# A four-layer decoder on eight cores: the interleaving of two batches on each engine is laid out anew

### What does this kernel compute?

```python
x = x + _L0_attn_ref(_layernorm(x, axis=-1), ...)              # windows of 64, 16 heads, causal
x = x + _L0_xattn_ref(_layernorm(x, axis=-1), ctx_1024, ...)   # 16 heads, 64 keys
x = x + _L0_ffn_ref(_layernorm(x, axis=-1), ...)               # 16 experts of width 256
x = x + _L1_attn_ref(...)
x = x + _L1_xattn_ref(..., ctx_1024, ...)
x = x + _L1_ffn_ref(...)                                       # quantized, width 512
x = x + _L2_attn_ref(...)                                      # 16 heads, 256 keys
x = x + _L2_xattn_ref(..., ctx_1024, ...)
x = x + _L2_ffn_ref(...)                                       # 8 experts of width 512, 2 chosen
x = x + _L3_attn_ref(...)                                      # 16 heads, 256 keys
x = x + _L3_xattn_ref(..., ctx_1024, ...)
x = x + _L3_ffn_ref(...)
```

### What does the change do?

Only the four strings of `ORDER` are replaced. Their lengths are 573 (tensor), 474 (vector), 483 (scalar) and 95 (gpsimd) turns before.

```diff
--- before.py
+++ after.py
@@ -1678,29 +1678,29 @@
 END = "end"
 ORDER = dict(
     tensor=(
-        "0000001000110001010000100000110011011011111000001101010100101100100101101000100101011011011110011011"
-        "1100101001010101101010100101001001001001111011111100100100000010001000011011000110100101010111101100"
-        "1110111011010101010011100010000110101000101011100010010010101100101010101101100111000101000011010110"
-        "1101100101011101100100011110000111011000101101100000010111100000111111100010000111010111001001000110"
-        "1100101011000110100110111000011101000011000110101100001101000111101011001101100110111101101111011001"
-        "1001001001010100111001011100100100100111011011110111010101011011011001111"
+        "0010000000100011001000001001010011010110011101011011001000101000110101100100011001011011011101011101"
+        "1010101001010011101011000101010001001001111011111000110100000010010000110001110011100001010111011010"
+        "1111100111011001011001100100000110011001001100010110010001001110101001011011110001110100000101100101"
+        "1101110001011011101000101011010000011010011100000100000101010110111100010111101111000101100110101101"
+        "0100011100001001101001100100011011010110001010110100111001001011011011101100101010111101101111011100"
+        "1010000101010011111010011000100010101101011011101111001101011011011001111"
     ),
     vector=(
-        "2002022000211000000000112101210011110011110012002001001000000101012001111111011111101101000002011000"
-        "1110111010011110001001001100111001001000110100000000011101111101011111110101010000001010101111010101"
-        "0100000100011000000010101001110001010011101101100110000110100110100001111001010110100001111111111100"
-        "0101101111100011010101011011110000110100100000001110011000100011000110101110010101010001101111110111"
-        "11111111000000010010101100000001110111111111110100001101110100110120101011"
+        "2000222000210110000000001212101011101011110012002100100000001001012011111110011111011100010001010001"
+        "1101101100111100010110001001111000010001100001000000111011110101111111120101000010001101001111011001"
+        "0010001000001000100100100010100101010110111011110110010001100101000101101001000111100100111111110101"
+        "0001010101111100100111110001001001211000110111000101001000010100110000111101100000100111011111111111"
+        "11110111100000001000110101000000111011111011111110000110110110100111111000"
     ),
     scalar=(
-        "0010000010011101000000100010001010011110110010101111101000100000110010110011011011101011011001110100"
-        "0011010010001111101001110010000010111101000010001100011101010011110101011011000011010010010010100001"
-        "1101100100110100010001101010101110111101011100110100101001101010101110000111001000001011001100101101"
-        "1100001010010101010101101111000101000111111101111011110000000000000100010001100101000100110010011011"
-        "01011111111101111111110011000001101101101111001000000011101101110110111101001110110"
+        "0000001011001100000001100110000111001011110110000111100001100100010011010011001111110010110101110100"
+        "1100001010101011101101100000100011101010010110000010011011000111111100011010000110110100001010100011"
+        "0101001010111000000100111110011011111101101100010100101001100110101010100011100000010010100000000001"
+        "1100111100111111010111011010101010010111110111101111111000000000000010000000001101110011100001000110"
+        "11111111011011111111101101000001100111110111000010000011110101111110011100101101110"
     ),
     gpsimd=(
-        "01001100021010010211102201011022120100212200221201101111100001120101001101100101100100210110110"
+        "00011001120211201001100222221120001012210120000121010111120011110001011000010102101011100111100"
     ))
```

### Where does the old version spend its time?

One profiled execution on the slowest core, in us unless ns is written; L12 is line 12 of the kernel. 1 busy time (PEld: TensorE's weight loads), 2 busy tenths in 40 slices (PEclk: granted clock), 3 DMA queues, 4 the chain that ended last, 5 costly groups with the idle time before them and its releaser, 6 DMA issues.

```text
span 414.4 us, 6470 instructions; the slowest of 8 cores (402.0 to 414.4 us)
## 1 busy us (share of the span) xinstructions
PE 346.2 (84%) x2537; PEld 233.9 (56%) x2537; DVE 234.7 (57%) x657; ACT 184.6 (45%) x429; POOL 36.7 (9%) x57
## 2 busy tenths in 40 slices
PE   3988868998869888787678999999999678797875
PEld 2554435373747546443327689899897433245554
DVE  7585378564466544668797754211226795037636
ACT  3212423524433243588665458464424145453421
POOL 3003020002040031000000000000000000000011
PEclk9999977899885655875557888999999767599755
DMA  7999300000000046000000000000000000000000
GB/s 172 324 343 317 128 2 1 2 2 0 2 0 2 2 160 250 0 2 0 0 0 2 0 0 2 2 0 2 0 2 1 2 0 2 0 2 2 0 2 26
DMA packets 4367, 18.15 MB, mean 44 GB/s; under 512 B 1392, under 2 KB 2672, under 8 KB 3952
## 3 DMA queue, kind: packets, MB, share of 16 engines
q1 hardware_dynamic: 4336, 17.74, 13.2%
HBM read 17.47 MB, written 0.26 MB: 43 GB/s over the span
## 4 chain that ended last, share of the span: by engine, by line
PE 65%; DVE 19%; ACT 10%; issue 4%; POOL 2%; POOLq 0%; DVEq 0%; ACTq 0%
PE ps L1473 7%; PE ps L1460 7%; PE ps L544 5%; PE ps L528 3%; PE ps L496 2%; ACT e L712 2%; ACT e L581 2%; PE ps L932 2%; PE ps L1262 2%; PE ps L341 2%; PE ps L1282 2%; DVE negm L624 2%; PE ps L1291 2%; PE ps L244 2%; PE ps L410 2%
## 5 line engine op out<-in xcount | busy, mean ns | idle before, releaser
L175 POOL TENSOR_TENSOR rstd<-mv,neg_half 128x2 f32<-128x2 f32 x24 | 16.8, 699 | 359.1 <-DVE mv L147 311.2
L624 DVE TENSOR_REDUCE negm<-ps 128x8 f32<-128x512 f32 (+2 forms) x48 | 37.6, 817 | 3.0 <-PE ps L499 1.1
L1460 PE MATMUL ps<-weights_sb,scratch 128*128 128x128 f32 x256 | 33.6, 282 | 1.1 <-DVE x_sb L1537 1.1
L1460 PEld LDWEIGHTS ps<-weights_sb,scratch 128*128 128x128 f32 x256 | 32.2, 194 | 2.3 <-DVE x_sb L1537 1.6
L1501 ACT ACTIVATE scratch<-ps,weights_sb 128x256 f32<-128x256 f32 x64 | 25.1, 484 | 16.2 <-PE ps L1473 16.2
L1473 PE MATMUL ps<-xnT,weights_sb 128*128 128x256 f32 x128 | 32.2, 396 | 0.0
L528 PE MATMUL ps<-operands 32*64 32x256 f16 (+2 forms) x192 | 24.7, 335 | 7.1 <-ACT e L581 2.5
L712 ACT ACTIVATE e<-ps,negm 128x256 f32<-128x256 f32 x64 | 27.8, 486 | 2.0 <-DVE negm L728 1.8
L258 ACT ACTIVATE xnT<-ps 128x256 f32<-128x256 f32 x22 | 8.5, 386 | 44.2 <-PE ps L244 44.1
L581 ACT ACTIVATE e<-ps 128x512 f32<-128x512 f32 (+1 forms) x40 | 20.0, 534 | 17.4 <-PE ps L544 7.3
L244 PE MATMUL ps<-weights_sb,xn 128*128 128x128 f32 x48 | 13.2, 367 | 16.5 <-DVE xn L161 14.6
(11 more groups left out here) (341 smaller groups left out, 758.3 us busy)
## 6 DMA issues: line engine op xcount, KB each, us to landing
weights_sb<-in_weights SPq DMA_DIRECT2D x1, 6536.0 KB, 27.4
weights_sb<-in_weights SPq DMA_DIRECT2D x1, 4116.0 KB, 13.5
weights_sb<-in_weights SPq DMA_DIRECT2D x1, 1890.0 KB, 31.4
weights_sb<-in_weights SPq DMA_DIRECT2D x6, 257.5 KB, 8.8
weights_sb<-in_raw SPq DMA_DIRECT2D x1, 706.0 KB, 7.9
heads<-in_heads SPq DMA_DIRECT2D x1, 512.0 KB, 5.6
weights_sb<-in_raw SPq DMA_DIRECT2D x1, 384.0 KB, 6.1
weights_sb<-in_weights SPq DMA_DIRECT2D x1, 272.5 KB, 5.4
```

The lines of the kernel that those rows point to most:

```text
L624: nc.vector.tensor_reduce(out, scores, X, ALU.max, negate=True).then_inc(V.sem, V.hit(L, "max", u))
L1460: nc.tensor.matmul(out, S.scratch[:, (e % 2) * 1024 + c * SEQ + t * P:][:, 0:P], W(L, "w2")[:, (e * MOE_C + c) * P:][:, 0:P], start=c == 0 ...
```

### How long did it take before?

| | |
|---|---|
| Time, median of 3 (lowest to highest) | 414.37 us (413.35 to 415.7) |
| Profiled execution, its own time | 416.22 us |
| Its span (first to last instruction, slowest core) | 414.4 us |
| Spans of cores 0 to 7 | 412.9, 414.4, 405.7, 405.0, 405.8, 402.0, 405.1, 405.9 us |
| Mean granted TensorE clock of cores 0 to 7 | 0.802, 0.793, 0.842, 0.841, 0.846, 0.843, 0.842, 0.842 |
| Busy on core 1: TensorE, VectorE, ScalarE, GpSimd | 346.2, 234.7, 184.6, 36.7 us |

### What did the forecast say?

TensorE was taken to bound the kernel. About 3.5 us of idle time in the middle and 0.5 us elsewhere were to go, 414.4 - 4 = 410.4 us; it predicted 410.5 us, range 402 to 418 us.

### Faster or slower?

The edit saved 2.8% of the run time.

| | before | after |
|---|---|---|
| Time, median (lowest to highest), 6 executions each | 414.55 us (413.35 to 415.7) | 403.35 us (401.92 to 410.1) |
| Ratio | | 0.9716, 95% interval 0.9679 to 0.9752 |
| Spans of the profiled execution, cores 0 to 7 | cores 0 and 1: 412.9 and 414.4 us; the six others: 402.0 to 405.9 us | 395.8 to 400.1 us |

The 410.1 us is an execution in which two cores of one die had mean clocks of 0.807 and 0.812; the ratio leaves it out.

The account below looks back on a forecast made before the run.

Parts of the forecast that it names:

- the matmuls' own time at a low clock stays: TensorE's matmuls on the slowest core: their time at the low granted clock was to stay, with no saving.
- a sixth of TensorE's idle time in the middle: From 120 to 240 us on the slowest core: about a sixth of 21.9 us idle goes, some 3.5 us.
- the clock that the forecast assumed: Slowest core's TensorE, 120 to 240 us: granted clock 0.57 to 0.66, matmul time at low clock staying.
- the two clock courses: Middle stretches: slowest core at 0.57 to 0.66, core 5 at 0.63, 0.75, 0.82; low clock costs about 12 us.
- 0.5 us elsewhere: Outside the middle stretch of 120 to 240 us: about 0.5 us was to be saved.
- The rival named in the prediction: Head-by-head attention after 320 us: TensorE's idle 9.8 us grow by half, middle gains nothing, about 419 us; slower: chance 0.25.

### Why was the prediction wrong: more than half of the gain was a clock, and the forecast carried that clock over?

The forecast was 410.5 us, 4 us less than before; 403.35 us was measured, 11.2 us less. The step that failed is "the matmuls' own time at a low clock stays". The order's own saving came out at the forecast's 4 us, but not by the forecast's way: that a sixth of TensorE's idle time in the middle would go was a guess behind which no row stood, and that idle time grew.

**The clock did not stay.** In the trace of the kernel before, cores 0 and 1 were never granted more than 0.81 of full speed between 104 and 264 us; over the whole execution their mean clock was 0.802 and 0.793, that of the others 0.841 to 0.846. They spanned 412.9 and 414.4 us, the six others 402.0 to 405.9 us, and the time is that of the slowest core. With the new strings no core of the trace was held so. In three later sessions, on two chips, the kernel before took 407.75 to 408.14 us, 6.4 to 6.8 us less than the first time, and the changed kernel 404.06 and 402.86 us, as the first time (403.35 us).

What the low clock costs shows in executions of one and the same kernel. In one of 19 executions of the kernel before in a later session, cores 4 and 5 had mean clocks of 0.812 and 0.799, and it took 414.11 us, 6.4 us over the median of the 19, 407.75 us. The changed kernel met it too: in one of its first six executions cores 2 and 3 had 0.807 and 0.812, and it took 410.1 us, 6.8 us over its median. Of these executions each core's span and mean clock are on record, no trace. So the main cause of the measured outcome is that the kernel before was timed with cores at the low clock and the changed kernel, in its median, without: about 6.6 of the 11.2 us. The order is worth the rest: 3.7 and 5.3 us, or some 4.5 us, in the two later sessions that timed both kernels. The two executions with two low cores each, 414.11 and 410.1 us, are 4.0 us apart as well. The forecast's 410.5 us is what the changed kernel takes at the clock that the forecast assumed, as far as that one execution of 410.1 us can say.

The forecast had the two clock courses side by side and priced their difference (402.0 against 414.4 us, about 12 us), but then treated the slow course as a property of the core that any order would meet again. The price was somewhat high: core 5 with its 402.0 us was the fastest of the six, and some 2 us of the 12 come from its last twenty turns, 14.8 us where most cores had 17.0 us; at the last matmul core 1 is 9.4 us behind the mean of the six.

The Trainium skill, TensorE: Matmul & The Clock Gate, section "Seeing it yourself", describes a peak-current limit that takes a whole die to 13/16 of the clock, 81.2%, once a third core on it runs dense matmuls. The level agrees with the rows' 0.81; the reach does not: cores 2 and 3 of the same die were granted 1.00 from 104 to 125 and from 221 to 264 us while cores 0 and 1 had 0.81, and there the measurement decides.

What brings the low clock is not shown. The old order doesn't always bring it, and the new one doesn't always avoid it: the kernel before met it in 2 of 46 later executions (414.11 and 417.66 us), the changed kernel in 1 of 14 in all (410.1 us). Why all seven first timings of the kernel before lie at 413.35 to 416.22 us, though only one of them has its cores' clocks on record, stays open, and with it whether the 6.6 us would be had again.

**The order's own saving lies elsewhere than said.** "About a sixth of the 21.9 us of idle time in the middle, 3.5 us, and 0.5 us elsewhere" gave 4 us; the order gave 3.7 and 5.3 us. Yet between 120 and 240 us TensorE's idle time rose from 21.9 to 27.6 us on core 1, and from 24.3 to 25.9 us on core 5, whose clock was never at 0.81. Where the time went is read between marks of equal work: a turn is one character of TensorE's string, and a mark is the end of a turn's last matmul. With the new turns between 180 and 235 us alone, the kernel took 405.64 against 407.75 us. Here is that stretch of equal work, core 2 before:

```profile
179.27:235.31 56.04, 43.10 (x205) 24.59 (x205) 47.20 (x88) 37.66 (x114) 1.39 (x2) 0.73 0.00 1
```

and core 2 with those turns alone new:

```profile
178.21:232.96 54.75, 42.39 (x204) 23.92 (x205) 46.99 (x90) 37.66 (x114) 1.39 (x2) 0.75 0.00 1
```

The columns of busy time are TensorE, its weight loads, VectorE, ScalarE and GpSimd. The busiest engine is VectorE, not TensorE: 47.20 of 56.04 us and 46.99 of 54.75 us. Its work nearly stays and its idle time falls from 8.84 to 7.76 us, which is 1.1 of the 1.3 us. VectorE's waits in this stretch (engine, line, what it waited for: us in total, times, longest), core 2 before:

```profile
DVE x_sb L1093 <- PE ps L410: 2.8, 2, 1.9
DVE negm L728 <- PE ps L690: 2.1, 3, 1.5
DVE negm L1368 <- PE ps L1262: 2.0, 3, 1.6
DVE xn L161 <- POOL rstd L175: 1.0, 2, 0.8
DVE rden L741 <- ACT e L712: 0.3, 1, 0.3
```

and with the turns new:

```profile
DVE negm L728 <- PE ps L690: 2.3, 3, 1.4
DVE x_sb L1093 <- PE ps L410: 1.8, 1, 1.8
DVE negm L1368 <- PE ps L1262: 1.2, 3, 0.7
DVE rden L741 <- ACT e L712: 0.9, 1, 0.9
DVE scratch L1395 <- ACT scratch L1338: 0.5, 1, 0.5
DVE xn L161 <- POOL rstd L175: 0.3, 1, 0.3
DVE den L736 <- ACT e L712: 0.3, 1, 0.3
```

Three waits, for the output projection (L410), for the cross-attention's scores (L1262) and for the norm's root (L175), give up 2.5 us, and others take back 1.6 us. In turns 265 to 293 inside it, TensorE's marks are 24.1 us apart in every core with the old turns (cores 0 and 1 of the first trace, at the low clock, apart) and 21.7 us in every core with the new. Part of these 2.4 us is VectorE work that moved out of the turns: on core 2 it is busy 20.92 us there in 38 instructions before, and 19.45 us in 32 with the turns new; the whole stretch gains 1.3 us. The clock doesn't explain it: one core with 15.4 us of half clock (0.50, the level of 1.2 GHz) took 24.1 us with the old turns, others with 15.6 us of it took 21.7 us with the new, and so did those with 10 us. In these turns more or less half clock changed nothing, and the forecast's idle time of TensorE was the wrong thing to count.

The other saving that repeats to the tenth is in the eight-expert net, where TensorE is the bound. Core 2 before and after, turns 332 to 381:

```profile
250.78:297.38 46.60, 45.41 (x323) 42.13 (x323) 11.46 (x45) 21.61 (x52) 1.39 (x2) 1.00 0.00 1
```

```profile
247.74:292.81 45.07, 45.07 (x324) 42.17 (x324) 11.79 (x45) 21.22 (x49) 1.39 (x2) 1.00 0.00 1
```

TensorE idles 1.19 us before and not at all after; the other 0.3 us is busy time. Its waits in that stretch, before, are exactly these, and after there are none:

```profile
PE ps L1460 <- DVE x_sb L1537: 0.8, 1, 0.8
PE ps L244 <- DVE xn L161: 0.4, 1, 0.4
```

The longer of the two as it came about (start, length, what; in brackets the idle time before it and what ended it), core 2 before:

```profile
291.25 0.22 PE L1462 MATMUL ps<-biases,blocks 128*128 128x128 bf16 x1
291.57 0.61 DVE L1537 SCALAR_TENSOR_TENSOR x_sb<-ps,gate,x_sb 128x128 f32<-128x128 f32 x2 [4.85 <-PE ps L1462]
292.24 1.16 PE L1460 MATMUL ps<-weights_sb,scratch 128*128 128x128 f32 x8 [0.77 <-DVE x_sb L1537]
```

VectorE was free, for 4.85 us. Its accumulation (L1537) could start only when TensorE had finished one expert's last matmul (L1462), and TensorE's next matmuls were again the same batch's and needed that accumulation. So TensorE waited for the way to VectorE and back. In the new order these blocks (L1460 with L1462) alternate here between the two batches, with four matmuls of another line (L1473), 1.08 us, between them, and the wait is gone.

A further 1 us or so goes between 39 and 75 us: 34.4 to 34.9 us where these turns are new, 35.6 to 35.9 us where they are old; no run isolates it.

**Not all of the saving stays where the turns changed.** With the turns between 180 and 235 us alone new, the mean core ends its last matmul some 3 us earlier (398.9 against 402.1 us), and 1.4 us of that lie in the new turns. Another 1.6 us lie in turns 409 to 512, which are the old ones: 52.4 us on the mean core against 54.0 us, with 23.1 us at half clock against 27.9 us. Core 2 before, and with the earlier turns new:

```profile
314.99:369.26 54.27, 42.36 (x362) 21.60 (x362) 26.61 (x53) 25.32 (x46) 1.39 (x2) 0.75 0.00 1
```

```profile
312.40:365.09 52.69, 40.73 (x361) 21.28 (x362) 26.60 (x53) 25.35 (x46) 1.39 (x2) 0.77 0.00 1
```

The same old turns took 52.6 us where all turns up to 235 us were new; with all turns new the stretch takes 53.6 to 53.7 us. So a change of turns can also shift what clock later turns meet. No run isolates that.

**The last twenty turns: the clock again.** They take 17.0 us or 14.8 us, whatever the kernel. First core 2 before, then core 5 before, then core 0 of the kernel with all turns new but these:

```profile
385.86:402.84 16.98, 12.51 (x60) 9.14 (x60) 10.03 (x48) 3.69 (x11) 2.79 (x4) 0.52 0.01 1
```

```profile
384.28:399.09 14.81, 9.68 (x61) 7.10 (x60) 9.95 (x48) 3.72 (x11) 2.78 (x4) 0.76 0.00 1
```

```profile
380.40:395.21 14.81, 9.70 (x60) 7.10 (x60) 9.96 (x48) 3.70 (x11) 2.78 (x4) 0.76 0.00 1
```

The same instructions, TensorE busy 12.5 or 9.7 us, granted clock 0.52 or 0.76: between the levels of 1.2 and 2.4 GHz, most of the stretch at the lower one or only half of it. Old turns with the short end (core 5, and the third row) show that it isn't the order of those turns. But how often a core gets it goes with what comes before: the long end (16.8 to 17.0 us) in 24 of 30 cores where the turns around 235 to 311 us are old (undisturbed cores only), in 6 of 48 where all from 235 to 364 us are new. With the new turns between 311 and 366 us alone (among the 30) it was 5 of 8, and the kernel gained nothing (407.56 against 407.75 us). What sets it is open.

**Why the cores' 7 us come out as 3.7 or 5.3 us.** The mean core ends its last matmul 6.1 to 7.4 us earlier in the three traces of the changed kernel than the six cores without 0.81 in the trace before, but the time is the slowest of eight. In the trace where the changed kernel took 404.12 us, the median core spans about 398 us, and two cores 402.0 and 402.3 us; the first has the long end:

```profile
382.43:399.44 17.01, 12.61 (x61) 9.19 (x60) 10.44 (x49) 3.63 (x11) 2.78 (x4) 0.51 0.00 1
```

The other has the short end and lost its time in turns 200 to 243: 35.3 us with 17.1 us at half clock, where core 7 took 33.0 us with 8.6 us of it.

**The rival named in the prediction**, that TensorE waits at the head for one batch and its idle time after 320 us grows by half, didn't come: between 320 and 360 us core 1's TensorE is busy 30.19 us before and 34.10 us after, core 5's 33.07 and 34.41 us, and no kernel with only part of the turns new was slower than the kernel before.

### What carries over to other kernels?

Where the kernel before is timed with some cores at another clock than the rest, price that clock apart from the change, and ask whether the changed kernel will meet it: here it was 6.6 of 11.2 us, and the same change was worth 3.7 and 5.3 us in later sessions. Compare cores at marks of equal work, find the engine that is busiest between two marks, and count that engine's idle time: in the two stretches looked at here the new order took 1.1 of VectorE's 8.8 us and all of TensorE's 1.2 us. Look in an order for two turns of one batch in a row where the second needs another engine's answer to the first. And judge by the slowest of the cores: the mean core gained about 7 us, the kernel 3.7 or 5.3 us.

### What did the runs show of the hardware that was not expected?

- A granted clock of at most 0.81 on two cores of a die, 160 us long, while the two other cores of that die had 1.00; the two ended their last matmul 8.0 and 9.4 us behind the mean of the other six. In nine further traces no core showed 0.81.
- The same kernel took 414.55 us in one session and 407.75 to 408.14 us in three later ones, the changed one 402.9 to 404.1 us in all three that timed it. One execution each of both kernels with two cores at a mean clock near 0.80 took 6.4 and 6.8 us more than the median of the executions timed with it.
- Equal instructions at the end of the kernel take 14.8 or 17.0 us and, but for one core in 80, nothing between, by whether TensorE's clock there is at half for about 7 or about 16 us.
- Where VectorE was the busiest engine, more or less half clock changed nothing: 21.7 us for turns 265 to 293 with 9.9 us of half clock and with 15.6 us alike.
